# Feed-forward of a quantised cross-attention stack on 8 cores: VectorE's rounding, next tile's absolute maximum and FF2 product ahead of the inverse scale and the integer parts of the row sum

**Profiler page.** How to read it: one execution, slowest core, us unless ns; L and a number is a source line. 1 busy time by engine, 2 the same in 40 slices (tenths; PEclk the granted TensorE clock), 3 DMA queues, 4 the chain that set the end, 5 groups by cost and what they waited for, 6 DMA issues and landing times.

```text
span 852.9 us, 19277 instructions; the slowest of 8 cores (838.8 to 852.9 us)
## 1 busy us (share of the span) xinstructions
PE 676.8 (79%) x7613; PEld 385.8 (45%) x7613; DVE 605.8 (71%) x1517; ACT 499.4 (59%) x812; POOL 318.0 (37%) x361
## 2 busy tenths in 40 slices
PE   0177979999898887888887777957887887788887
PEld 0152444444444354556543355523445454454644
DVE  6865969899999287788758696767986544745462
ACT  3766758788787633588842475553664153446453
POOL 4847441001911236469607653545074241100000
PEclk9997989999999997999999777878987799678989
DMA  9216754200000170000200101356103301210000
GB/s 210 91 38 160 158 124 96 69 2 2 3 2 2 27 188 1 1 2 2 64 1 2 42 1 77 93 136 159 27 2 82 88 1 47 63 48 1 1 1 15
DMA packets 22554, 45.37 MB, mean 53 GB/s; under 512 B 3908, under 2 KB 14796, under 8 KB 21416
## 3 DMA queue, kind: packets, MB, share of 16 engines
q1 hardware_dynamic: 22464, 44.15, 20.9%
HBM read 37.97 MB, written 6.17 MB: 52 GB/s over the span
## 4 chain that ended last, share of the span: by engine, by line
PE 37%; DVE 24%; POOL 10%; issue 10%; ACT 8%; POOLq 4%; DVEq 4%; DMA 1%; SPq 0%; ACTq 0%
PE ps L1725 9%; DVE mx L2455 7%; PE ps L1518 4%; PE ps L1797 4%; PE ps L1887 2%; POOL xs L962 2%; DVE arena L2559 2%; POOL arena L1124 2%; ACT weights L735 2%; PE ps L1551 2%; PE ps L2112 2%; PE ps L1756 1%; PE ps L2062 1%; PE ps L1806 1%; DVE arena L2676 1%
## 5 line engine op out<-in xcount | busy, mean ns | idle before, releaser
L2455 DVE TENSOR_REDUCE mx<-ps 128x1 f32<-128x1024 f32 x160 | 192.8, 1216 | 38.1 <-PE ps L1725 37.1
L1725 PE MATMUL ps<-arena 112*32 112x512 bf16 (+1 forms) x2816 | 188.1, 377 | 28.6 <-DMA arena<-self_stacks_dram 13.7
L1339 ACT ACTIVATE work<-ps 128x512 f32<-128x512 f32 x320 | 183.4, 592 | 45.8 <-PE ps L1725 37.4
L1725 PEld LDWEIGHTS ps<-arena 112*32 112x32 bf16 x2816 | 75.4, 98 | 112.8 <-issue 35.4
L1797 PE MATMUL ps<-work,values 128*32 128x256 f32 (+2 forms) x1344 | 110.3, 389 | 0.5 <-ACT oT L1365 0.5
L1518 PE MATMUL ps<-ident 128*128 128x512 bf16 x344 | 98.1, 414 | 14.0 <-DVE attn L2501 4.1
L1197 ACT ACTIVATE work<-work,magic,rs 128x288 f32<-128x288 f32 x36 | 19.6, 616 | 70.8 <-DVE rs L2296 70.8
L1143 POOL TENSOR_TENSOR arena<-arena,mx 128x1232 f32<-128x1232 f32 x20 | 44.8, 2242 | 40.2 <-DVEq L2562 39.3
L1518 PEld LDWEIGHTS ps<-ident 128*128 128x128 bf16 x344 | 33.8, 105 | 55.2 <-issue 23.4
L1797 PEld LDWEIGHTS ps<-work,values 128*32 128x32 f32 (+2 forms) x1344 | 43.4, 112 | 28.2 <-ACT oT L1365 3.7
L1438 ACT ACTIVATE work<-ps 77x512 f32<-77x512 f32 x80 | 43.4, 587 | 20.6 <-PE ps L1887 20.6
(11 more groups left out here) (259 smaller groups left out, 1328.1 us busy)
## 6 DMA issues: line engine op xcount, KB each, us to landing
arena<-self_stacks_dram SPq DMA_DIRECT2D x10, 432.0 KB
arena<-in_wrows_dram SPq DMA_DIRECT2D x5, 648.0 KB, 7.5
stk<-in_wrows_dram SPq DMA_DIRECT2D x5, 648.0 KB, 12.5
bias_row<-in_bias_dram SPq DMA_DIRECT2D x2, 1584.0 KB, 11.4
self_stacks_dram<-int_mem SPq DMA_DIRECT2D x14, 216.0 KB
arena<-self_stacks_dram SPq DMA_DIRECT2D x13, 216.0 KB
arena<-in_wctxT_dram SPq DMA_DIRECT2D x2, 1296.0 KB, 8.8
weights<-in_wfc_dram SPq DMA_DIRECT2D x4, 432.0 KB, 10.7
```

Of the source, the lines that this page charges most:

```text
L1339: act.activation(probs[0:kn, slot, half * 512:(half + 1) * 512], ps[0:kn, half, :], ACT.Exp).then_inc(at.exp_done, 1)
L1725: ins = pe.matmul(dst[c:c + 32], weights[:, c:c + 32], moving, start=True, stop=True, skip_group_check=True)
L2455: dve.tensor_reduce(mx[:, j, i, 0:1], src, AX.X, ALU.max).then_inc(at.pass1_free, 1)
```

**Starting point.**

| what | value |
|---|---|
| median of 3 timed runs (lowest to highest) | 851.6 us (847.32 to 855.83) |
| the profiled execution, its time and its span | 854.65 us, 852.9 us |
| TensorE, VectorE, ScalarE, GpSimd busy | 676.8, 605.8, 499.4, 318.0 us |
| feed-forward of layer 0 | 475.3 to about 532.6 us of the span |
| feed-forward of layer 1 | 735.1 to about 756.7 us |
| VectorE busy, 485 to 510 us and 510 to 532 us | 23.51 of 25.00 us, 14.39 of 22.00 us |
| granted TensorE clock in these two | 0.73, 0.77 |
| FF2 product on VectorE (L2710) | 0.52 us |
| scale, inverse scale and integer parts in one piece (516.24 to 517.25 us) | 1.01 us |

**Computes.**

```python
def quant_act(x):
    s = jnp.max(jnp.abs(x), axis=-1, keepdims=True) / 127.0 + 1e-08
    q = jnp.clip(_ste_round(x / s), -127.0, 127.0)
    return (q, s, jnp.sum(q, axis=-1, keepdims=True))

def quant_linear(q, s, qsum, w, b):
    ...
    acc = jnp.einsum('bnk,ok->bno', q, qw) - qsum * zw
    return acc * (s * sw) + b
...
    h = layer_norm(x, ln3_g, ln3_b, 1e-05)
    q8, s, sm = quant_act(h)
    h = quant_linear(q8, s, sm, wfc1, bfc1)        # 288 -> 1152
    h = jax.nn.gelu(h, approximate=False)
    q8, s, sm = quant_act(h)
    return x + quant_linear(q8, s, sm, wfc2, bfc2) # 1152 -> 288
```

**Patch.** Only the order of VectorE's operations within its feed-forward loop changes; the other engines' programs stay as they are. The absolute maximum of tile t moves from the head of step t + 2 into step t + 1, behind the scaling of FF1 and the rounding. The scale and the inverse scale follow one drain after the FF2 product of that step, and the integer parts come last in the step.

```diff
                 for step in range(nt + 5):
-                    if 0 <= step - 2 < nt:
-                        t = step - 2
-                        dve.wait_ge(f_out, g0 + t + 1)
-                        dve.tensor_reduce(amax2[:, t:t + 1], ff[t % 4], AX.X, ALU.max, apply_absolute_value=True)
-                        dve.drain()
-                        dve.tensor_scalar(sc2[:, t:t + 1], amax2[:, t:t + 1], 1.0 / 127.0, 1e-8, ALU.mult, ALU.add)
-                        dve.drain()
-                        dve.reciprocal(rs2[:, t:t + 1], sc2[:, t:t + 1]).then_inc(f_scale, 1)
                     if step < nt:
...
-                    if 0 <= step - 3 < nt:
+                    if 0 <= step - 3 < nt and (step - 3) % 2 == 0:
                         t = step - 3
-                        if t % 2:
-                            dve.wait_ge(f_sum, l * (NT // 2) + t // 2 + 1)
-                        else:
-                            dve.wait_ge(f_y, g0 + t + 1)
-                            if t >= 2:
-
-                                dve.wait_ge(ft_ready, g0 + t - 1)
-                            dve.tensor_scalar(ffq[t % 2][:, 0:FF], ff[t % 4], MAGIC, None, ALU.subtract, ALU.add,
-                                              accum_out=qsum2[:, t:t + 1])
-                            dve.drain()
-                        integer_parts(ffq[t % 2][:, FF:FF + ZR].unsqueeze(1), qsum2[:, t:t + 1], qres2[:, t:t + 1], 3)\
-                            .then_inc(f_q, 1)
+                        dve.wait_ge(f_y, g0 + t + 1)
+                        if t >= 2:
+
+                            dve.wait_ge(ft_ready, g0 + t - 1)
+                        dve.tensor_scalar(ffq[t % 2][:, 0:FF], ff[t % 4], MAGIC, None, ALU.subtract, ALU.add,
+                                          accum_out=qsum2[:, t:t + 1])
+                    if 0 <= step - 1 < nt:
+                        t = step - 1
+                        dve.wait_ge(f_out, g0 + t + 1)
+                        dve.tensor_reduce(amax2[:, t:t + 1], ff[t % 4], AX.X, ALU.max, apply_absolute_value=True)
                     if l and step == 5:
                         keys_and_values("vip", 1, 0)
                     if step >= 5:
...
                             for k in range(2):
                                 statistics(xs, 2 * (step - nt - 2) + k)
+                    dve.drain()
+                    if 0 <= step - 1 < nt:
+                        t = step - 1
+                        dve.tensor_scalar(sc2[:, t:t + 1], amax2[:, t:t + 1], 1.0 / 127.0, 1e-8, ALU.mult, ALU.add)
+                        dve.drain()
+                        dve.reciprocal(rs2[:, t:t + 1], sc2[:, t:t + 1]).then_inc(f_scale, 1)
+                    if 0 <= step - 3 < nt:
+                        t = step - 3
+                        if t % 2:
+                            dve.wait_ge(f_sum, l * (NT // 2) + t // 2 + 1)
+                        integer_parts(ffq[t % 2][:, FF:FF + ZR].unsqueeze(1), qsum2[:, t:t + 1], qres2[:, t:t + 1], 3)\
+                            .then_inc(f_q, 1)
```

**After the run.** The kernel now needs 1.7% more time.

The changed kernel takes 863.76 us (median of 4 runs, 862.52 to 865.83), the kernel before 849.46 us in the same comparison. The ratio is 1.0166, with a 95% interval of 1.0117 to 1.0216: slower by 1.7%, or 14.3 us (9.9 to 18.3 by the interval). In some executions one die's cores run at a lower granted clock and the time is some per cent longer; all medians and ratios here leave those out.

The account below looks back on a forecast made before the run. VectorE was taken to set the pace in layer 0's feed-forward. Five steps add 5.5 to 8.7 us, the start about 0.4, tail about even, layer 1 nothing: 6 to 9 on 851.6, predicted 858 us, range 852 to 865.

Parts of the forecast that it names:

- The loop through the GELU: Layer 0's feed-forward: VectorE's maximum waits for GELU behind ScalarE's copy; 6.4 to 7.1 us per step, 5.5 to 8.7 added.
- the forecast's other way: Layer 0's feed-forward: GELU not held back by the copy, VectorE stays the limit; gains 4 to 5 us, near 847.
- The small operations: VectorE's tiny operations in layer 0's feed-forward: most stretches under GpSimd's bias go (0.87 us for one column against 0.16).
- The tail: End of layer 0's feed-forward: integer parts now also wait behind the FF2 product, about even against the drains saved.
- The start and layer 1: Layer 0's first integer parts come about 0.4 us later; layer 1's two tiles keep practically the same order, no change.
- The likeliest case: Whole kernel: time within 1% of the kernel before, given a chance of 0.56.

**Why the prediction had the right side and too little of the loss.**

The main cause of the loss: VectorE's integer parts, which release TensorE's transposes, now stand last in VectorE's step, behind two waits for other engines that themselves depend on the previous tile's integer parts. With the integer parts alone moved back ahead of the maximum, layer 0's feed-forward took 57.4 us against 70.8 with the whole change and 56.4 before, and the kernel took 0.6% more than the kernel before (853.4 us) in place of 1.7% (863.8 us).

- **The loop through the GELU: right, in mechanism and size.** The forecast was that VectorE's early absolute maximum waits for a GELU that stands on ScalarE behind the copy of transposes, which wait for the integer parts of the step before; 6.4 to 7.1 us per step. Most of the steps after took 6.7 to 7.4 us, and tiles 0 to 5 grew from 26.7 to 34.4 us, 7.7 us (5.5 to 8.7 was forecast). With the GELU put ahead of the copy on ScalarE and nothing else, VectorE's wait for it fell from 11.6 to 0.3 us on one core and these tiles took 28.5 us. That was also the condition of the forecast's other way, a gain to 847 us with a GELU that isn't held back and VectorE as the limit. It did not come: the kernel took 860.3 us, with VectorE waiting 16.9 us for FF2 ahead of the integer parts on one core.
- **The small operations: a term missed.** The forecast took most of the stretches under GpSimd's bias as gone. Those are, but GpSimd's residual add, released by the FF2 product just before, now stretches the cast: 0.49 us instead of 0.15 in a steady step, 0.81 in the tail. That puts the step at 6.7 us, not 6.4, at the higher clock and at 7.4, not 7.1, at the lower. The Trainium skill (SBUF — State Buffer, section "SBUF: two separate sides") says that VectorE and GpSimd share a pair of ports, which GpSimd's operations and some kinds of VectorE's take as an exclusive lock for a whole instruction. The trace agrees: the cast ends at 506.24 us, the add at 506.21.
- **The tail: the step that failed.** The prediction had it "about even against the drains saved". It grew from 14.4 to 20.9 us, 6.5 us. The integer parts of tiles 6 and 7 wait for the FF2 product, hence for the transposes of the tile ahead and the FF2 that stands behind them: a second loop, 5.4 to 6.5 us per tile, where before the integer parts of tile 7 came 1.9 us behind those of tile 6. With the integer parts put ahead of the product, and the early maximum kept, the tail took 12.0 us.
- **The clock: left out of the tail's term.** In that loop TensorE stands idle 0.7 to 3.0 us at a time, for the integer parts or for the product. The granted clock in the tail was 0.50 to 0.58 after and 0.79 to 0.95 before, so on one core one tile's transposes and FF2 took 1.52 and 2.91 us instead of 0.88 and 1.64, and both are in the loop. With unread matmuls put into TensorE's idle time and the changed order kept, the clock in the tail was 1.00 and the tail 14.2 us. The same matmuls in the kernel before left its stage at 56.4 us and its tail at 13.9 us against 14.4. So most of the tail's extra time needs both: the order that exposes TensorE, and the clock that it loses. The Trainium skill (TensorE: Matmul & The Clock Gate, section "Why this matters for your kernels") advises against idle gaps between bursts of matmuls for this reason. The trace agrees: with the gaps filled the clock rose from at most 0.58 to 1.00.
- **The start and layer 1: right.** The first tile's integer parts came 0.3 us later (0.4 forecast), and layer 1 took 21.3 us against 20.9, where no change was forecast.

The sum was 6 to 9 us and the outcome 14.3: the steps gave 7.7, the start 0.3, and the tail that was counted as zero 6.5. The time of 863.8 us lies in the range of 852 to 865, near its upper end, and there by luck: the forecast added to 851.6 us, while the kernel before took 849.5 in the comparison, and 851.6 with the measured loss would be 865.9. The likeliest case, within 1%, was not what came.

What the forecast did not see is that the early maximum is not needed for the loss. With the maximum and the scales back in their old place and the integer parts still last, the stage took 68.5 us and the kernel 865.2: with no wait for the GELU, the product's wait for FF2 (3.1 us on one core in tiles 0 to 5) and the stretches under the bias, under which the integer parts fell again (2.2 us), made these tiles 32.4 us long, and the tail was 20.8.

**What to carry to other kernels.**

In a loop over tiles that runs on several engines, find the operation that releases another engine's next piece (here four tiny ones, about 1 us with the scales) and don't put it behind a wait for something that this release itself leads to, not even to save it from being stretched. For each wait that is moved, follow the other engines' orders back from it: if the chain comes back to the same engine one step earlier, its length is the new step, whatever the busy times say. Count the tail by itself: there other work has run out, the chains stand bare, and an engine that idles there may also be granted a lower clock.

**What the runs showed of the hardware.**

More work on TensorE made a stage shorter: six unread matmuls of 512 columns per tile, 1.46 us at the higher clock, took the tail from 20.9 to 14.2 us, with the granted clock going from 0.50 to 0.58 up to 1.00 and the order of all else kept. In the kernel before, where VectorE's integer parts stand ahead of the product in a step, the same matmuls raised the clock too (in the tail from 0.79 to 0.95 up to 0.92 to 1.00) and left the stage at 56.4 us.

Whether a VectorE operation is stretched by GpSimd went by the operation. Under GpSimd's adds the casts and adds of one to three columns took up to 1.0 us instead of about 0.16, until one of GpSimd's instructions ended (with the integer parts straight behind the rounding, a cast that began with the bias at 500.8 us took 1.02 us), while scaling, maximum and rounding of 1152 columns took their usual 1.34 to 1.42 us.
